# A graph-attention kernel: the broadcasts of node and type rows cut into halves, each half behind another product

## The chip, the cores and the metric

The kernel runs on 1 core of a Trainium2 chip. Times are device microseconds of one execution; the profile is of one execution on the same kind of chip. Engine names: PE is the matrix engine (PEld its weight loads), DVE the vector engine, ACT the scalar engine, POOL the GpSimd engine (which here issues the gathers), SP the sync engine (which here issues the other transfers).

## The reference, cut to what matters

One layer of graph attention over 3,125 nodes and 50,000 edges (sorted by destination), then a mixture of experts with 16 experts of which each node uses two. The change lies in the attention over the edges:

```python
Q = (enh @ Wq + bq); K = (enh @ Wk + bk); V = (enh @ Wv + bv)      # per node, 4 heads of 64
rel = rel_w[edge_relations]                                          # 64 types, 64 wide
mod_k = K[src] + 0.2 * rel[:, None, :]
scores = einsum('ehd,ehd->eh', Q[dst], mod_k) / 8
w = segment_softmax(scores, dst)
agg = segment_sum(w[:, :, None] * V[src], dst)
...
x = x + ffn(layernorm(x))                                            # top 2 of 16 experts
```

## The kernel before

The program has four stages: projections of all nodes (keys and values go to the table `kv_table` in device memory), the edge phase, the closing of the attention (output product and norms), and the experts. The change is in the edge phase alone.

**Units of the edge phase.** A step is 128 edges. Two steps are a pair (`p`, 220 of them), four steps a quad (`g`, 110), eight steps an oct (`o` or `m`, 55; `BATCHES` and `OCTS` are both 55), 32 steps a chunk (`ch`, 14), so that a chunk is four octs.

**What is done with an oct.** POOL gathers, for each step, 128 rows of keys and values (2 KB each, 256 KB for a step) from `kv_table` (`gather`, line 626; four gathers for a quad; it runs at most `DEPTH` = 4 quads ahead of `a_red`, the count of reduced quads). The one-hot matrices that PE needs are made by DVE from two rows of numbers that are broadcast over all 128 partitions: the destination of each edge within its node tile (`d_row`, two buffers; `node_hot`, line 855, makes `hot_t` of it) and the type of each edge (`t_row`, one buffer; `type_hot`, line 860, makes `hot_r`). A row for an oct is 1,024 numbers of 2 bytes, 2 KB on each partition, 256 KB in all. PE multiplies `hot_r` with the relation vectors (`relations`, line 1734), `hot_t` with the queries (`queries`, line 1722: six products for a pair), turns `hot_t` (`turn_hot`, line 1742), and sums weighted values (`sums`, line 1760). DVE adds the relation vectors to the keys (`add_relation`, line 868, one for a quad), multiplies keys and queries (`multiply`, line 875, one for a pair; it counts in `a_prod`), reduces to scores (`reduce`, line 881), adds sums into `acc` (`add_sums`, line 887), and once in a chunk takes maxima for the softmax. ACT weighs the values (line 1500).

**DVE's order in one oct** (lines 985 to 1024): `add_relation`, `type_hot` of the next oct, `multiply` 0, sums, `add_relation`, `multiply` 1, sums, `reduce`, `multiply` 2, sums, `multiply` 3, `node_hot` of the oct after the next, `reduce`, sums.

**What sets the order of the broadcasts.** SP issues them from one queue in program order, and a wait holds all that stands behind it. In the loop of lines 1310 to 1319 each turn issues the node row of oct `m`, once `node_hot` of oct `m-2` is done (`a_hot`), and then the type row of oct `m`, once `type_hot` of oct `m-1` is done (`a_typ`):

```python
def load_nodes(m):
    a_hot.wait(sp, m - 2)
    sp.dma_start(d_row[:, m % 2, :], bcast(d_rows[8 * m:8 * m + 8, :]...)).then_inc(s_dr[m % 2], 16)
def load_types(m):
    a_typ.wait(sp, m - 1)
    sp.dma_start(t_row[:, :], bcast(t_rows[8 * m:8 * m + 8, :]...)).then_inc(s_tr, 16)
```

`type_hot` of oct `m-1` runs near the start of oct `m-2`, and `node_hot` of oct `m-1` has run by then. So the type row of oct `m` and the node row of oct `m+1` leave together there, 512 KB. The type row is used about one oct later, the node row at the end of the next oct. Every fourth turn has four small loads more between the two (`load_breaks`, 24.5 KB each, for the maxima of a chunk).

Of the kernel before, what the change touches and what calls it, by code (L numbers as in the profile page):

```python
# [13 lines left out]
P = 128  # L14
# [29 lines left out]
BATCHES = OCTS  # L44
# [100 lines left out]
def build(nc, A, out):  # L145
    ctx = ExitStack()
    with ctx:
# [9 lines left out]
        def dram(name, shape, dt=F32):  # L157
            return nc.dram_tensor(name, shape, dt, kind="Internal").ap()

        def bcast(v, n=P):  # L160
            return v.partition_broadcast(n)
# [41 lines left out]
        d_rows = dram("d_rows", (STEPS, P), BF16)  # L203
        t_rows = dram("t_rows", (STEPS, P), BF16)
# [116 lines left out]
        def eb(name, shape, dt=F32):  # L321
# [4 lines left out]
        d_row = eb("d_row", [P, 2, 8 * P], BF16)  # L326
        t_row = eb("t_row", [P, 8 * P], BF16)
# [136 lines left out]
        s_dr = [sem(f"s_dr{i}") for i in range(2)]  # L464
        s_tr = sem("s_tr")
        s_bk = [sem(f"s_bk{i}") for i in range(2)]
        a_hot, a_typ, a_q, a_rel, a_add, a_prod, a_red = (
            Count(sem(n)) for n in ("a_hot", "a_typ", "a_q", "a_rel", "a_add", "a_prod", "a_red"))
# [238 lines left out]
        def _(v):  # L707
            c = Chain(v, s_dve)
# [144 lines left out]
            dve_at["brk"] = c.n  # L853

            def node_hot(m):
                v.wait_ge(s_dr[m % 2], 16 * (m // 2 + 1))
                b_tr.wait(v, m - HB_N)
                v.tensor_scalar(hot_t[:, m % HB_N, :], d_row[:, m % 2, :], part[:, 0:1], None, ALU.is_equal).then_inc(a_hot.sem, 1)

            def type_hot(m):  # L860
                v.wait_ge(s_tr, 16 * (m + 1))
                a_rel.wait(v, m - 1)
                v.tensor_scalar(hot_r[:, :], t_row[:, :], part_r[:, 0:1], None, ALU.is_equal).then_inc(a_typ.sem, 1)

# [120 lines left out]
            for o in range(LAST_OCT):  # L985
# [32 lines left out]
                if o + 2 < BATCHES:  # L1018
                    node_hot(o + 2)
# [254 lines left out]
        def _(sp):  # L1274
# [5 lines left out]
            for i in range(2):  # L1280
                sp.dma_start(rel[i * R:(i + 1) * R, :], A["rel_w"]).then_inc(s_rel, 16)

            def load_nodes(m):
                a_hot.wait(sp, m - 2)
                sp.dma_start(d_row[:, m % 2, :], bcast(d_rows[8 * m:8 * m + 8, :].rearrange("s c -> (s c)"))).then_inc(s_dr[m % 2], 16)

            def load_types(m):
                a_typ.wait(sp, m - 1)
                sp.dma_start(t_row[:, :], bcast(t_rows[8 * m:8 * m + 8, :].rearrange("s c -> (s c)"))).then_inc(s_tr, 16)

            def load_breaks(ch):
                m_dif.wait(sp, ch - 2)
# [4 lines left out]
            for t in range(NODE_TILES):  # L1297
                if t == ROWS_AT:
                    sp.wait_ge(s_dve, dve_at["rowst"])
                    for i, table in enumerate((t_rows, d_rows)):  # L1300
                        sp.dma_start(table.rearrange("(q p) c -> p q c", p=PP), rowst[:, i, :, :]).then_inc(s_rows, 16)
                if t == LOADS_AT:
                    sp.wait_ge(s_rows, 32)
                    load_types(0)
                    load_nodes(0)
                    load_nodes(1)
                s_kv.wait(sp, t)
                sp.dma_start(kv_table[t * P:(t + 1) * P, :], kvq[:, t % NS, :]).then_inc(s_kst[t % NS], 16)
            load_types(1)
            for m in range(2, BATCHES):  # L1310
                if m == BRK_AT:
                    sp.wait_ge(s_dve, dve_at["brk"])
                    sp.dma_start(b_rows.rearrange("(q p) c -> p q c", p=PP), brk_st[:, :, :]).then_inc(s_brk, 16)
                    sp.wait_ge(s_brk, 16)
                    load_breaks(0)
                if m % 4 == 2 and m > 4:
                    load_breaks(m // 4)
                load_nodes(m)
                load_types(m)
            assert CHUNKS == (BATCHES - 3) // 4 + 1  # L1320

            a_q.wait(sp, PAIRS - 1)
# [657 lines left out]
```

## Time and profile before

| | |
|---|---|
| runs | 1361.63 us median of 3 (1357.37 to 1373.97) |
| the profiled execution | 1365.43 us |
| its span | 1363.7 us |
| granted clock of PE over the span | 0.878 |
| edge phase in the span | about 95 to 845 us |
| DMA over the span | 215.77 MB, mean 158 GB/s |

The span runs from the first to the last instruction of the profile; 1.7 us of the execution lie around it. Busy times of an engine are sums over its instructions. "Idle before" is the time in which an engine stood still ahead of an instruction, and behind the arrow stands what ended it: an instruction that it waited for; "issue", where the profile shows nothing that was waited for; "remote", where the awaited semaphore rose at a time to which the profile has no instruction's end.

### The profile page before, as it was taken

To read this page: it belongs to the slowest core of one execution; us is meant where nothing else is said; L and a number is where in the kernel's file an instruction comes from. 1 tells how busy PE (TensorE), PEld (TensorE's weight loads), DVE (VectorE), ACT (ScalarE), POOL (GpSimd) and SP (SyncE) were. 2 spreads that over 40 slices of the span, in tenths; PEclk is the share of its full clock that TensorE was granted. 3 is DMA by queue.
4 is the path that set the end of the run, shared out by engine and by line. 5 is a ranking of instruction groups with operands and counts; after the bars stand their busy time and mean duration, and the time that the engine had idled before them with its cause. 6 is when DMAs were issued, how large, how long until landed. Compare 5 with 4: busy or idle time off the path is not lost.

```text
span 1363.7 us, 23897 instructions
## 1 busy us (share of the span) xinstructions
PE 1067.4 (78%) x7032; PEld 844.4 (62%) x7033; DVE 894.0 (66%) x1856; ACT 666.5 (49%) x2365; POOL 728.2 (53%) x714
## 2 busy tenths in 40 slices
PE   8977656767766677667676667799599999999997
PEld 3444444555545555455454455567389999999996
DVE  5666957777666776677677767989944444434443
ACT  5532547666656666576666658567511111111110
POOL 5465555555554655556555463666055555355653
PEclk9988778987778877788887888997699999999998
DMA  7266666666656656567665574602744443654332
GB/s 216 100 192 200 193 191 187 203 182 188 193 178 196 195 179 189 178 195 218 189 185 188 168 226 129 209 5 91 252 133 102 101 117 76 204 149 94 56 56 27
DMA packets 112993, 215.77 MB, mean 158 GB/s; under 512 B 19403, under 2 KB 57211, under 8 KB 112891
## 3 DMA queue, kind: packets, MB, share of 16 engines
q0 software_dynamic: 47488, 132.68, 35.1%
q1 hardware_dynamic: 59973, 80.16, 18.4%
q10 hardware_dynamic: 5430, 1.73, 0.6%
q8 instruction: 45, 0.74, 0.2%
q14 instruction: 57, 0.47, 0.1%
HBM read 191.96 MB, written 22.54 MB: 157 GB/s over the span
## 4 chain that ended last, share of the span: by engine, by line
PE 42%; DVE 17%; issue 15%; ACT 10%; another core or an unknown queue 7%; DMA 7%; DVEq 1%; POOL 1%; ACTq 0%; POOLq 0%; PEldq 0%
PE qe_ps L1918 10%; ACT wv L1500 8%; PE bank L1927 6%; PE qe_ps L1730 6%; DMA out<-room,slot_i 6%; PE bank L1770 4%; DVE ring L879 3%; PE bank L1918 3%; PE qe_ps L1770 2%; DVE ring L873 2%; PE qe_ps L1648 2%; DVE acc L891 1%; PE qe_ps L1835 1%; DVE score L885 1%
## 5 line engine op out<-in xcount | busy, mean ns | idle before, releaser
L630 POOL DMA_INDIRECT ring<-kv_table,src_idx x440 | 424.4, 965 | 344.9 <-DVE score L885 212.9
L1500 ACT ACTIVATE wv<-ring,wgt 128x64 f32<-128x64 f32 x1628 | 407.4, 337 | 73.2 <-remote 64.4
L1730 PE MATMUL qe_ps<-q,hot_t 128*128 x1320 | 229.3, 310 | 154.4 <-issue 103.5
L1730 PEld LDWEIGHTS qe_ps<-q,hot_t 128*128 128x128 bf16 x1320 | 132.3, 108 | 224.4 <-issue 197.1
L1770 PE MATMUL bank<-wv,hotf 128*128 128x260 f32 x588 | 182.1, 435 | 29.7 <-issue 22.3
L695 POOL DMA_INDIRECT out<-room,slot_i x64 | 122.4, 1913 | 153.3 <-DMA out<-room,slot_i 88.3
L1918 PEld LDWEIGHTS qe_ps<-xg_t,ring 128*128 128x128 f32 x1536 | 181.2, 192 | 11.1 <-issue 7.1
L1918 PE MATMUL qe_ps<-xg_t,ring 128*128 128x128 f32 x1536 | 182.2, 275 | 6.5 <-DVE ring L1231 5.8
L1619 ACT ACTIVATE act<-qe_ps 128x512 f32<-128x512 f32 x64 | 38.2, 597 | 300.7 <-PE qe_ps L1918 150.3
L879 DVE TENSOR_TENSOR ring<-ring,qe_ps 128x512 f32<-128x512 f32 x220 | 149.1, 678 | 48.5 <-remote 45.0
L1770 PEld LDWEIGHTS bank<-wv,hotf 128*128 128x128 f32 x588 | 118.4, 219 | 55.5 <-issue 29.6
L873 DVE TENSOR_TENSOR ring<-ring,bank 128x1024 f32<-128x1024 f32 x110 | 133.3, 1212 | 22.4 <-remote 14.0
L885 DVE TENSOR_REDUCE score<-ring 128x16 f32<-128x1024 f32 x110 | 133.4, 1213 | 0.2
L1494 ACT ACTIVATE hotf<-bank 128x512 f32<-128x512 bf16 x110 | 60.8, 593 | 147.2 <-remote 102.8
L1927 PE MATMUL bank<-ring 128*128 x512 | 121.0, 379 | 0.0
L891 DVE TENSOR_TENSOR acc<-acc,bank 128x260 f32 x147 | 61.4, 418 | 72.8 <-remote 65.8
L1231 DVE COPY ring<-ring 128x2048 f32 x64 | 79.1, 1237 | 42.8 <-issue 39.9
L1770 PE MATMUL qe_ps<-wv,hotf 128*128 128x260 f32 x292 | 94.2, 448 | 9.5 <-issue 5.0
L1927 PEld LDWEIGHTS bank<-ring 128*128 128x128 f32 x512 | 92.3, 190 | 10.1 <-issue 0.2
L689 POOL DMA_INDIRECT ring<-x_table,slot_i x64 | 75.3, 1177 | 34.1 <-issue 18.9
L1770 PEld LDWEIGHTS qe_ps<-wv,hotf 128*128 128x128 f32 x292 | 60.3, 225 | 22.4 <-issue 8.2
L1252 DVE TENSOR_TENSOR ring<-act,qe_ps 128x512 f32<-128x512 f32 x32 | 22.0, 688 | 71.5 <-ACT act L1619 61.5
(339 smaller groups left out, 1493.6 us busy)
## 6 DMA issues: line engine op xcount, KB each, us to landing
ring<-in_w SPq DMA_DIRECT2D x48, 512.0 KB, 6.9
t_row<-t_rows SPq DMA_DIRECT2D x55, 256.0 KB
d_row<-d_rows SPq DMA_DIRECT2D x55, 256.0 KB
ring<-kv_table,src_idx POOLq DMA_INDIRECT x440
kv_table<-ring SPq DMA_DIRECT2D x25, 256.0 KB, 2.0
out<-acc SPq DMA_DIRECT2D x26, 128.0 KB, 1.7
x_table<-ring SPq DMA_DIRECT2D x26, 128.0 KB, 1.9
ring<-in_x SPq DMA_DIRECT2D x12, 256.0 KB, 8.8
```

What stands on the lines that cost most here:

```text
L630: pool.indirect_dma_start(ring[:, u, place(g) * D:(place(g) + 2) * D], None, kv_table, bass.IndirectOffsetOnAxis(ap=src_idx[:, 4 * g + u:4 ...
L689: pool.indirect_dma_start(xg[:, b % XB, :], None, x3_table, bass.IndirectOffsetOnAxis(ap=slot_i[:, b:b + 1], axis=0)).then_inc(s_xg[b % XB ...
L695: pool.indirect_dma_start(out, bass.IndirectOffsetOnAxis(ap=slot_i[:, b:b + 1], axis=0), y_st[:, b % YB, :], None, compute_op=ALU.add).the ...
L873: v.tensor_tensor(k, k, rel_ps[:, at:at + 4 * HD].rearrange("p (u d) -> p u d", u=4).unsqueeze(2).to_broadcast([P, 4, H, HD]), ALU.add).th ...
L879: v.tensor_tensor(k, k, q_ps[p % AHEAD].rearrange("p (u c) -> p u c", u=2), ALU.mult).then_inc(a_prod.sem, 1)
L885: v.tensor_reduce(s, by_head(k_rows(g)), AX.X, ALU.add).then_inc(a_red.sem, 1)
L1231: v.tensor_copy(w_block[:, b % 2, :], w[:, 0:2 * KC * HID]).then_inc(f_cw.sem, 1)
L1500: ins = act.activation(wv[:, g % WV_N, u, h, 0:HD], v_rows(g)[:, u, h * HD:(h + 1) * HD], ACT.Copy, scale=w[:, col:col + 1])
L1730: ins = pe.matmul(q_ps[p % AHEAD][:, u * D:(u + 1) * D], hot_t[:, p // 4 % HB_N, hot_cols(p, u)], tile_of(q3, q_tiles[p % 4])[:, k * D:(k ...
L1770: ins = pe.matmul(task_bank(("sum", p))[:, 0:H * HB], hotf[:, g % HF_N, u, :], wv[:, g % WV_N, u, :, :].rearrange("p h d -> p (h d)"), sta ...
L1918: ins = pe.matmul(bank[1 + 2 * m + i][:, h * P:(h + 1) * P], w_block[:, i, at:at + P], xg_t[:, i, c * P:(c + 1) * P], start=(c == 0), stop ...
L1927: ins = pe.matmul(bank[6 + i][:, 0:D], hid_t[:, i, c * P:(c + 1) * P], w[:, at:at + D], start=(c == 0), stop=(c == HC - 1))
```

## The change

Each row is broadcast in two halves of 512 numbers, 128 KB each, so 220 transfers stand where 110 stood; the waits of `type_hot` and `node_hot` count both halves. The order on SP is new: in the turn of oct `m` the type row of oct `m` comes first, its second half behind the first product of oct `m-2` (`a_prod`, pair `4(m-2)`), and then the halves of the node row of oct `m+1`, behind the third and the fourth product of the same oct. The node row of oct 2 is moved ahead of the loop. The bytes are the same.

```diff
@@ -853,12 +853,12 @@
             dve_at["brk"] = c.n
 
             def node_hot(m):
-                v.wait_ge(s_dr[m % 2], 16 * (m // 2 + 1))
+                v.wait_ge(s_dr[m % 2], 32 * (m // 2 + 1))
                 b_tr.wait(v, m - HB_N)
                 v.tensor_scalar(hot_t[:, m % HB_N, :], d_row[:, m % 2, :], part[:, 0:1], None, ALU.is_equal).then_inc(a_hot.sem, 1)
 
             def type_hot(m):
-                v.wait_ge(s_tr, 16 * (m + 1))
+                v.wait_ge(s_tr, 32 * (m + 1))
                 a_rel.wait(v, m - 1)
                 v.tensor_scalar(hot_r[:, :], t_row[:, :], part_r[:, 0:1], None, ALU.is_equal).then_inc(a_typ.sem, 1)
 
@@ -1280,13 +1280,13 @@
             for i in range(2):
                 sp.dma_start(rel[i * R:(i + 1) * R, :], A["rel_w"]).then_inc(s_rel, 16)
 
-            def load_nodes(m):
+            def load_nodes(m, h):
                 a_hot.wait(sp, m - 2)
-                sp.dma_start(d_row[:, m % 2, :], bcast(d_rows[8 * m:8 * m + 8, :].rearrange("s c -> (s c)"))).then_inc(s_dr[m % 2], 16)
-
-            def load_types(m):
+                sp.dma_start(d_row[:, m % 2, h * 4 * P:(h + 1) * 4 * P], bcast(d_rows[8 * m + 4 * h:8 * m + 4 * h + 4, :].rearrange("s c -> (s c)"))).then_inc(s_dr[m % 2], 16)
+
+            def load_types(m, h):
                 a_typ.wait(sp, m - 1)
-                sp.dma_start(t_row[:, :], bcast(t_rows[8 * m:8 * m + 8, :].rearrange("s c -> (s c)"))).then_inc(s_tr, 16)
+                sp.dma_start(t_row[:, h * 4 * P:(h + 1) * 4 * P], bcast(t_rows[8 * m + 4 * h:8 * m + 4 * h + 4, :].rearrange("s c -> (s c)"))).then_inc(s_tr, 16)
 
             def load_breaks(ch):
                 m_dif.wait(sp, ch - 2)
@@ -1301,12 +1301,16 @@
                         sp.dma_start(table.rearrange("(q p) c -> p q c", p=PP), rowst[:, i, :, :]).then_inc(s_rows, 16)
                 if t == LOADS_AT:
                     sp.wait_ge(s_rows, 32)
-                    load_types(0)
-                    load_nodes(0)
-                    load_nodes(1)
+                    for h in range(2):
+                        load_types(0, h)
+                    for h in range(4):
+                        load_nodes(h // 2, h % 2)
                 s_kv.wait(sp, t)
                 sp.dma_start(kv_table[t * P:(t + 1) * P, :], kvq[:, t % NS, :]).then_inc(s_kst[t % NS], 16)
-            load_types(1)
+            for h in range(2):
+                load_types(1, h)
+            for h in range(2):
+                load_nodes(2, h)
             for m in range(2, BATCHES):
                 if m == BRK_AT:
                     sp.wait_ge(s_dve, dve_at["brk"])
@@ -1315,8 +1319,13 @@
                     load_breaks(0)
                 if m % 4 == 2 and m > 4:
                     load_breaks(m // 4)
-                load_nodes(m)
-                load_types(m)
+                load_types(m, 0)
+                a_prod.wait(sp, 4 * (m - 2))
+                load_types(m, 1)
+                if m + 1 < BATCHES:
+                    for h in range(2):
+                        a_prod.wait(sp, 4 * (m - 2) + 2 + h)
+                        load_nodes(m + 1, h)
             assert CHUNKS == (BATCHES - 3) // 4 + 1
 
             a_q.wait(sp, PAIRS - 1)
```

SP's queue ahead of the loop and in its first turns, before (`s_rows` tells that the rows stand in device memory, `x2` that a row stands for two alike):

```order
L1289 DMA t_row<-t_rows 128x1024 [waits s_rows]
L1285 DMA d_row<-d_rows 128x1024 x2
L1308 DMA kv_table<-ring 128x512 [waits s_kv] x2
L1289 DMA t_row<-t_rows 128x1024 [waits a_typ]
L1285 DMA d_row<-d_rows 128x1024 [waits a_hot]
```

The same place now:

```order
L1289 DMA t_row<-t_rows 128x512 [waits s_rows]
L1289 DMA t_row<-t_rows 128x512
L1285 DMA d_row<-d_rows 128x512 x4
L1309 DMA kv_table<-ring 128x512 [waits s_kv] x2
L1289 DMA t_row<-t_rows 128x512 [waits a_typ] x2
L1285 DMA d_row<-d_rows 128x512 [waits a_hot] x2
L1289 DMA t_row<-t_rows 128x512 [waits a_typ]
L1289 DMA t_row<-t_rows 128x512 [waits a_typ,a_prod]
L1285 DMA d_row<-d_rows 128x512 [waits a_hot,a_prod] x2
```

Ahead of the first oct six transfers stand where three stood, and the waits for products begin with the type row of oct 2.

SP's queue in the middle of the loop, at a turn with the small loads of a chunk (`brk`), before:

```order
L1285 DMA d_row<-d_rows 128x1024 [waits a_hot]
L1289 DMA t_row<-t_rows 128x1024 [waits a_typ]
L1295 DMA brk<-b_rows 32x392 [waits m_dif]
L1295 DMA brk<-b_rows 32x392 x3
L1285 DMA d_row<-d_rows 128x1024 [waits a_hot]
```

The same place now:

```order
L1289 DMA t_row<-t_rows 128x512 [waits a_typ]
L1289 DMA t_row<-t_rows 128x512 [waits a_typ,a_prod]
L1285 DMA d_row<-d_rows 128x512 [waits a_hot,a_prod] x2
L1295 DMA brk<-b_rows 32x392 [waits m_dif]
L1295 DMA brk<-b_rows 32x392 x3
L1289 DMA t_row<-t_rows 128x512 [waits a_typ]
```

The small loads stood between the type row and the node row that leave together; now they stand behind the second half of that node row, so behind the fourth product. On DVE, POOL, PE and ACT the instructions and their order are the same in both kernels.

## Rows read from the trace of the kernel before

**Rows 1.** Stretches: length, busy PE, PEld, DVE, ACT, POOL, clock, DMA share, GB/s.

```profile
95.00:845.00 750.00, 513.43 (x3428) 378.21 (x3428) 545.37 (x1004) 469.11 (x1842) 413.96 (x430) 0.82 0.62 190
```

**Rows 2.** Waits in 160 to 830 us: total, times, longest.

```profile
POOL ring L630 <- DVE score L885: 192.0, 46, 8.3
PEld qe_ps L1730 <- issue: 178.7, 134, 4.1
...
DVE acc L891 <- remote: 81.3, 19, 7.7
...
DVE ring L879 <- remote: 45.0, 12, 7.9
...
DVE ring L873 <- remote: 14.0, 3, 12.5
```

**Rows 3.** Groups by line, 160 to 830 us: busy, mean ns, idle before.

```profile
L630 POOL DMA_INDIRECT ring<-kv_table,src_idx x383 | 368.9, 963 | 301.8 <-DVE score L885 192.0 <-issue 99.3 <-ACT wv L1500 10.6
...
L858 DVE TENSOR_SCALAR hot_t<-d_row,part 128x1024 bf16<-128x1024 bf16 x48 | 23.7, 493 | 0.0
L863 DVE TENSOR_SCALAR hot_r<-t_row,part_r 128x1024 bf16<-128x1024 bf16 x48 | 23.3, 485 | 0.0
```

**Rows 4.** Timeline of POOL: one run of twelve gathers, and the next run's start.

```profile
500.77 0.94 POOL L630 DMA_INDIRECT ring<-kv_table,src_idx  x1 [7.97 <-DVE score L885]
...
514.80 0.95 POOL L630 DMA_INDIRECT ring<-kv_table,src_idx  x1 [0.30 <-issue]
519.41 0.94 POOL L630 DMA_INDIRECT ring<-kv_table,src_idx  x1 [3.67 <-DVE score L885]
```

**Rows 5.** Timeline of PE and DVE at the end of that run.

```profile
512.24 0.27 PE L1730 MATMUL qe_ps<-q,hot_t 128*128 x1 [0.44 <-issue]
514.34 0.27 PE L1730 MATMUL qe_ps<-q,hot_t 128*128 x1 [1.84 <-issue]
...
516.60 0.42 DVE L891 TENSOR_TENSOR acc<-acc,qe_ps 128x260 f32 x1 [6.27 <-remote]
...
517.93 0.60 PE L1730 MATMUL qe_ps<-q,hot_t 128*128 x2 [1.07 <-issue]
```

**Rows 6.** Timeline of SP: the two broadcasts of an oct.

```profile
505.44 0.32 SPq L1289 DMA_DIRECT2D t_row<-t_rows  x1
505.80 0.44 SPq L1285 DMA_DIRECT2D d_row<-d_rows  x1
```

**Rows 7.** Stretches (columns as in rows 1) behind these broadcasts, and at the next run's end.

```profile
509.00:511.00 2.00, 2.00 (x26) 1.63 (x25) 1.33 (x2) 0.60 (x3) 1.44 (x2) 0.82 1.02 354
535.00:537.00 2.00, 0.68 (x2) 0.39 (x2) 0.69 (x1) 0.00 (x0) 0.59 (x1) 0.50 0.92 307
537.00:539.00 2.00, 1.92 (x8) 1.49 (x8) 1.75 (x3) 1.63 (x5) 0.00 (x0) 0.50 0.77 297
```

**Rows 8.** Timeline of SP, POOL and PE at that next run's end.

```profile
533.97 0.42 SPq L1285 DMA_DIRECT2D d_row<-d_rows  x1
534.64 0.95 POOL L630 DMA_INDIRECT ring<-kv_table,src_idx  x1 [0.30 <-issue]
...
537.08 1.44 PE L1730 MATMUL qe_ps<-q,hot_t 128*128 x6 [0.80 <-issue]
```

**Rows 9.** Waits of SP's queue.

```profile
SPq L1289 <- DVE hot_r L863: 286.2, 21, 19.6
```

**Rows 10.** Timeline of DVE: one of the shortest octs, from type_hot to type_hot.

```profile
577.56 0.48 DVE L863 TENSOR_SCALAR hot_r<-t_row,part_r 128x1024 bf16<-128x1024 bf16 x1
577.96 0.68 DVE L879 TENSOR_TENSOR ring<-ring,qe_ps 128x512 f32<-128x512 f32 x1
...
587.06 0.48 DVE L863 TENSOR_SCALAR hot_r<-t_row,part_r 128x1024 bf16<-128x1024 bf16 x1
```

**Rows 11.** The page, last part: issues of DMAs, KB each, us to landing.

```profile
ring<-in_x SPq DMA_DIRECT2D x12, 256.0 KB, 8.8
...
ring<-kv_table SPq DMA_DIRECT2D x1, 128.0 KB, 4.3
```

## The prediction

> **What bounds the kernel now.** I read the stretches first, then the waits, then the timeline at one place. The edge phase takes 750 of the 1363.7 us, with DVE busy for 545, PE for 513, POOL for 414 and the DMA engines at 0.62 [rows 1]: nothing is full there, so the phase is made of waits. The list of waits shows a circle. POOL waits 192.0 us, in 46 pieces, for a reduction on DVE; DVE stands 81.3 us ahead of `add_sums` and 45.0 us ahead of `multiply`, both of which take results of PE; and weight loads of PE stand 178.7 us at "issue", with nothing that the profile shows they waited for [rows 2]. What is not in that circle matters most here. `node_hot` and `type_hot`, the two readers of the broadcast rows, have 0.0 us of idle time before 48 instructions each [rows 3]: no row is ever late. And `add_relation`, the one instruction of DVE that waits for a gather, stood 14.0 us in three pieces [rows 2], so gathers are not late either.
>
> The timeline tells what PE's "issue" is. POOL issues twelve gathers in a row, from 500.77 to 514.80, one each 1.28 us (14.03 us by 11 steps), the last done at 515.75; it then stands 3.67 us until a reduction [rows 4]. Late in this run PE's products come one at a time: of the six of one pair, the first starts at 512.24, the next 2.1 us later, and only from 517.93 do they come at full pace; DVE, which needs sums of PE, stands 6.27 us [rows 5]. So PE slows late in a run of gathers, DVE then waits for PE, POOL gets its four quads ahead and waits for DVE, PE recovers, and it begins again.
>
> Does this slow stretch hang on the transfers, which the change could ease, or on POOL's issuing, which it doesn't touch? The next run tells. Its last broadcast leaves at 533.97 and its last gather at 534.64, done at 535.59. PE runs six products in 1.44 us from 537.08, 1.5 us after POOL's last [rows 8], while the DMA engines still move 297 GB/s from 537 to 539, nearly the 307 of the 2 us before; in those same two stretches PE's busy time is 0.68 us, then 1.92 [rows 7]. In the first run the distance from POOL's end to full pace is 2.2 us. PE's recovery follows the end of POOL's run, and full DMA engines beside it don't hold it.
>
> **The change part by part.** The sum is made against the profiled execution, 1365.4 us.
>
> *More issues on SP.* 110 more transfers at 0.32 to 0.44 us each [rows 6] are 35 to 48 us on SP. SP waits 286.2 us at this very place for `type_hot` [rows 9], so it has the room: 0. Without that cover it would be 48.
>
> *The type row.* Its first half leaves when the whole row left; the second waits for the first product of the oct. In one of the shortest octs `type_hot` starts at 577.56, the product at 577.96 and it ends at 578.64; the next `type_hot` starts at 587.06 [rows 10]. The second half so has 8.4 us to land. A load of 128 KB landed in 4.3 us, one of 256 KB in a crowd of others in 8.8 [rows 11]. At 4.3 nothing waits; at 8.8 each of some 14 such short octs (one in a chunk) would wait 0.4 us, 6 us in all. Nothing in the profile speaks for a gain below nothing at this wait, which is 0.0 now. I take 0, by the row of the same size. Behind a late `type_hot` would stand the first product of the oct on DVE, and PE's `relations`.
>
> *The node row.* Its halves leave behind the third and the fourth product of oct m-2 and are read at the end of oct m-1, a whole oct (9.5 us at least [rows 10]) later. Where PE's slow stretch delays the fourth product, SP's queue stands; behind it are the type row of the next turn, which waits for a `type_hot` that itself stands behind that product on DVE, and the small loads for the maxima, which are used more than two octs later. So 0, and no second wait behind it.
>
> *Less crowding at the start of an oct.* Behind the two broadcasts of 505.44 and 505.80 [rows 6] the engines reach 354 GB/s [rows 7], against the 205 that POOL's pace asks for (262,144 B by 1.28 us). 512 KB at 354 GB/s push the gathers behind them back by 1.5 us. Half of it, the node row, now moves 5 us or more down the oct. What that can be worth on the path is bounded by the waits for gathers: at most the 14.0 us [rows 2], at least nothing, as POOL is up to four quads ahead. I take 0, by the timeline, in which DVE stands for PE.
>
> *The first octs.* Six issues stand where three stood ahead of the first oct: at most 3 x 0.44 = 1.3 us, I take 1.
>
> *A rule weighed.* Rows 3 show that no row is waited for. The Trainium skill, "DMA: Bandwidth & Descriptors" (section "Anatomy of one DMA"), gives each transfer a fixed cost of about 2.0 us beside its bytes, which speaks against halves: 110 more would be 220 us if they lay end to end on the path. By that the time would be near 1585; by the row all of it lies beside other work. No run here shows a half landing.
>
> The sum: 1365.4 + 0 + 0 + 0 + 0 + 1 = 1366.4 for a profiled execution. The runs' median is 3.8 us under the profiled one, so 1362.6; I say 1362.
>
> **The rivals.**
>
> *Faster: the slow stretches end with the landing of the gathers, and the broadcasts delay it.* For it speaks that both stretches end within a few us of the run's last landing, and that 354 GB/s behind the broadcasts is far over POOL's pace. Against it speaks 537 to 539 us, with full engines and PE at full pace. Price: 1.5 us for 512 KB, half of it moved away, at the 46 waits of POOL [rows 2]: 46 x 0.75 = 34 us, so 1328. The Trainium skill, "DMA: Bandwidth & Descriptors" (section "Issuing engines are not separate DMA queues"), says that transfers of all issuing engines share the same 16 engines; by that the broadcasts do take room from the gathers, and rows 7 agree with their 354, but they also show that this room is not what PE lacks.
>
> *Slower: the second half of the type row comes late.* Place: `type_hot` at the start of an oct, whose first product and whose `relations` stand behind it. It decides from a landing over 8.4 us on. For it speaks the 8.8 us of a 256 KB load [rows 11] and that the half is queued while gathers run; against it, the 4.3 us, and 0.0 us of waiting now at a slack only 0.6 us longer. With landings at 10.4 us, 2.0 us in each of 14 short octs: 28 us, so 1390.
>
> *The spread doesn't happen.* The first product ends 1.1 us after `type_hot` starts [rows 10], so the type halves leave almost together, as the whole row did, and only the node halves move. The time is then again 1362, which is in the forecast.
>
> **How the numbers follow.** No change: 0.78, with its own range from 1347 (1361.6 less the 14.0 of the gathers) to 1376 (1361.6 plus 6, plus 1.3, plus half the spread of the runs shown, 8.3, rounded down). Faster by the first rival: 0.13, at 1328. Slower by the second: 0.09, at 1390. About 2% is what a measurement of this kernel can tell from no change, 1334 to 1389; so faster 0.13, same 0.78, slower 0.09. The range, 1340 to 1380, holds the forecast's case whole, and of each rival its weak end alone (less than its full price), since each rival left out at its price is about one in ten.
>
> **What would show it.** Right: `node_hot` and `type_hot` still with about 0 us of idle time; POOL's runs of gathers as long as now, PE's slow products late in them and their end 1.5 to 2.2 us after POOL's last; SP with four issues in an oct, two 0.6 us apart at its start and two some 4 to 6 us later; the edge phase within 15 us of 750. Wrong on the fast side: PE's "issue" total of 178.7 well down, with shorter stops of DVE ahead of `add_sums`. Wrong on the slow side: idle time ahead of `type_hot` ended by the DMA of `t_row`, and PE's `relations` behind it. A runs' pattern that changes by itself (fewer or more gathers in a run) with neither of these would say that I missed what sets the rhythm.

## The result, and the profile after

The changed kernel takes 1378.17 us (median of 15 runs, 1373.22 to 1390.46) where the kernel before, run beside it, takes 1369.87 (15 runs, 1357.37 to 1383.46): a ratio of 1.0091, 95% interval 1.0060 to 1.0122. Ratios count fast runs alone, which leaves out three of these 15 (1378.55 to 1383.46), so this one lies over the 1.0061 of the two medians. The forecast was no change, 1362 us; the kernel became slower by 0.9%, which is less than the 2% of the chances, but a loss, and the forecast missed it. That 1378.17 lies within the stated 1340 to 1380 is the width of that range and no merit of the sum, which has no term for this loss.

The profiled execution of the changed kernel took 1383.38 us (span 1381.6), 18 us over the one of before. That is 5 above the median of its own runs, and the one of before lies 4 below its own, so about half of the difference between the two traces is ordinary spread.

The edge phase in the changed kernel, as stretches (columns as in [rows 1]), first the same 95 to 845 us, then a stretch of equal work, from `type_hot` of oct 10 to `type_hot` of oct 50:

```profile
95.00:845.00 750.00, 513.78 (x3323) 375.49 (x3322) 525.93 (x965) 450.39 (x1769) 401.53 (x419) 0.80 0.61 185
229.80:806.46 576.66, 399.32 (x2600) 297.43 (x2600) 405.50 (x751) 367.91 (x1481) 307.70 (x321) 0.81 0.61 185
```

The same forty octs in the kernel before, with its total of POOL's waits for a reduction there:

```profile
222.35:784.38 562.03, 386.30 (x2592) 289.12 (x2593) 406.31 (x751) 367.67 (x1479) 308.33 (x321) 0.82 0.62 189
...
POOL ring L630 <- DVE score L885: 160.9, 39, 8.0
```

The work of DVE and POOL is the same to the instruction (751 and 321), and so is the time that it takes: DVE 406.3 and 405.5 us, POOL 308.3 and 307.7. The stretch is 14.6 us longer, and POOL's idle time in it, stretch less busy time, grew from 253.7 to 269.0, by 15.3. PE is the exception: its busy time grew by 13.0 us, from 386.3 to 399.3, at nearly the same number of records (2592 and 2600) and a granted clock of 0.82 and 0.81. So the same 15 us can be read as longer pauses of POOL and DVE or as slower products of PE; this pair of traces doesn't say which comes first. What ended POOL's pauses, in the changed kernel over these forty octs, and then the waits of [rows 2] over 160 to 830 us:

```profile
POOL ring L630 <- DVE score L885: 182.7, 40, 8.0
...
POOL ring L630 <- DVE score L885: 211.9, 46, 8.3
PEld qe_ps L1739 <- issue: 127.8, 109, 4.0
DVE acc L891 <- remote: 98.0, 19, 7.8
DVE ring L879 <- remote: 38.6, 10, 7.9
```

POOL's wait for DVE's reduction is 21.8 us longer in the forty octs, at the same number of pauses (39 and 40). In the longer window DVE stands 98.0 us ahead of `add_sums` (before: 81.3). The other two members of the circle of [rows 2] are shorter there: the weight loads of the queries stand 127.8 us at "issue" (before: 178.7), DVE ahead of `multiply` 38.6 (before: 45.0). Other weight loads stand longer instead: over all their lines in the forty octs "issue" adds up to 223 us before and 225 now. The readers of the rows, over 160 to 830 us, answer to [rows 3]:

```profile
L873 DVE TENSOR_TENSOR ring<-ring,bank 128x1024 f32<-128x1024 f32 x93 | 112.7, 1211 | 12.4 <-remote 12.4
...
L858 DVE TENSOR_SCALAR hot_t<-d_row,part 128x1024 bf16<-128x1024 bf16 x46 | 22.6, 491 | 0.0
L863 DVE TENSOR_SCALAR hot_r<-t_row,part_r 128x1024 bf16<-128x1024 bf16 x46 | 22.4, 487 | 0.0
```

No half is late: both stand at 0.0 us of idle time, as before, and the wait for gathers (L873) is 12.4 us, against 14.0.

One run of POOL and the pauses around it, which answers to [rows 4]:

```profile
571.93 0.94 POOL L630 DMA_INDIRECT ring<-kv_table,src_idx  x1 [7.86 <-DVE score L885]
...
585.96 0.95 POOL L630 DMA_INDIRECT ring<-kv_table,src_idx  x1 [0.30 <-issue]
591.89 0.94 POOL L630 DMA_INDIRECT ring<-kv_table,src_idx  x1 [4.99 <-DVE score L885]
```

The run has its twelve gathers in 14.03 us (585.96 less 571.93), as before. The pause behind it is 4.99 us where [rows 4] had 3.67. PE late in this run and behind it (the answer to [rows 5]), and SP's issues in this oct (to [rows 6]):

```profile
581.88 0.38 PE L1779 MATMUL bank<-wv,hotf 128*128 128x260 f32 x1 [1.05 <-issue]
583.31 0.59 PE L1779 MATMUL bank<-wv,hotf 128*128 128x260 f32 x1 [1.05 <-issue]
585.40 0.59 PE L1779 MATMUL bank<-wv,hotf 128*128 128x260 f32 x1 [1.49 <-issue]
586.81 0.17 PE L1797 MATMUL qe_ps<-frow,ones 128*128 128x4 f32 x1 [0.82 <-issue]
588.20 0.17 PE L1797 MATMUL qe_ps<-frow,ones 128*128 128x4 f32 x1 [1.22 <-issue]
588.92 1.45 PE L1739 MATMUL qe_ps<-q,hot_t 128*128 x6 [0.55 <-issue]
...
572.28 1.25 SPq L1285 DMA_DIRECT2D d_row<-d_rows  x2
576.59 1.12 SPq L1289 DMA_DIRECT2D t_row<-t_rows  x2
581.51 0.32 SPq L1285 DMA_DIRECT2D d_row<-d_rows  x1
590.12 0.32 SPq L1285 DMA_DIRECT2D d_row<-d_rows  x1
```

The slow stretch is there as before, and ends 2.0 us behind POOL's last gather (588.92 less 586.91), within the 1.5 to 2.2 of the two runs before. Of SP's four issues in this oct the first three stand where the prediction had put them (the first node half 4.9 us behind the type halves); the second node half follows 8.6 us after the first, as the fourth product stands behind the slow stretch. So the trace shows that no row is waited for, and that POOL's pauses are longer in this pair of traces. It doesn't show why.

### The profile page after: what moved, and what is told of

The parts are those of the page before. It is cut to its first block, busy times and chain, and to the rows that moved or that the text cites. A ratio compares the mean times of both kernels' runs of the same rounds, so it can differ in the third digit from the quotient of the medians.

```text
span 1381.6 us, 24164 instructions
## 1 busy us (share of the span) xinstructions
PE 1087.9 (79%) x7032; PEld 857.5 (62%) x7033; DVE 893.8 (65%) x1856; ACT 665.6 (48%) x2365; POOL 720.4 (52%) x714
## 4 chain that ended last, share of the span: by engine, by line
PE 45%; ACT 16%; DVE 13%; another core or an unknown queue 12%; issue 10%; DMA 1%; DVEq 1%; POOL 0%; SPq 0%; POOLq 0%; ACTq 0%; PEldq 0%
ACT wv L1509 13%; PE qe_ps L1927 12%; PE bank L1936 8%; PE qe_ps L1739 5%; PE bank L1927 4%; PE bank L1779 4%; DVE ring L879 2%; PE qe_ps L1779 2%; ACT hotf L1503 2%; PE qe_ps L1657 1%; PE qe_ps L1844 1%; PE bank L1754 1%; PE bank L1657 1%; PE qe_ps L1916 1%
## 5 line engine op out<-in xcount | busy, mean ns | idle before, releaser
L1739 PE MATMUL qe_ps<-q,hot_t 128*128 x1320 | 226.3, 311 | 116.9 <-issue 70.4
L1779 PE MATMUL bank<-wv,hotf 128*128 128x260 f32 x588 | 197.7, 465 | 30.2 <-issue 24.3
L695 POOL DMA_INDIRECT out<-room,slot_i x64 | 119.3, 1865 | 154.5 <-DMA out<-room,slot_i 90.6
L1779 PEld LDWEIGHTS bank<-wv,hotf 128*128 128x128 f32 x588 | 127.9, 236 | 60.7 <-issue 33.2
L873 DVE TENSOR_TENSOR ring<-ring,bank 128x1024 f32<-128x1024 f32 x110 | 133.2, 1211 | 18.6 <-remote 12.4
L689 POOL DMA_INDIRECT ring<-x_table,slot_i x64 | 71.3, 1115 | 34.1 <-issue 18.9
## 6 DMA issues: line engine op xcount, KB each, us to landing
ring<-in_w SPq DMA_DIRECT2D x48, 512.0 KB, 6.4
```

What stands on the lines that cost most here:

```text
L695: pool.indirect_dma_start(out, bass.IndirectOffsetOnAxis(ap=slot_i[:, b:b + 1], axis=0), y_st[:, b % YB, :], None, compute_op=ALU.add).the ...
L873: v.tensor_tensor(k, k, rel_ps[:, at:at + 4 * HD].rearrange("p (u d) -> p u d", u=4).unsqueeze(2).to_broadcast([P, 4, H, HD]), ALU.add).th ...
L1739: ins = pe.matmul(q_ps[p % AHEAD][:, u * D:(u + 1) * D], hot_t[:, p // 4 % HB_N, hot_cols(p, u)], tile_of(q3, q_tiles[p % 4])[:, k * D:(k ...
L1779: ins = pe.matmul(task_bank(("sum", p))[:, 0:H * HB], hotf[:, g % HF_N, u, :], wv[:, g % WV_N, u, :, :].rearrange("p h d -> p (h d)"), sta ...
```

## The experiments

Each kernel ran beside the kernel before on the same chip, in five groups. The groups differ: the kernel before takes 1399.37 us beside the first four kernels, 1403.47 beside the second four, 1371.3 beside the next seven (two groups, of three and four), and 1399.16 beside the last three. So ratios are compared, and first of all within a group. Of each edit the lines that matter are shown; counts, buffers and semaphores that follow from them are left out.

### The parts by themselves

`halves`: both rows in halves, in the order and behind the waits of the kernel before. Against the changed kernel:

```diff
-            for h in range(2):
-                load_nodes(2, h)
             for m in range(2, BATCHES):
...
-                load_types(m, 0)
-                a_prod.wait(sp, 4 * (m - 2))
-                load_types(m, 1)
-                if m + 1 < BATCHES:
-                    for h in range(2):
-                        a_prod.wait(sp, 4 * (m - 2) + 2 + h)
-                        load_nodes(m + 1, h)
+                for h in range(2):
+                    load_nodes(m, h)
+                for h in range(2):
+                    load_types(m, h)
```

> Both rows cut into halves as in the changed kernel, but issued in the order and behind the waits of before (both halves of a row together, nothing waits for a product). Theory 'size': twice as many transfers of half the size cost the 0.9%, then about 1.009 of before. Theory 'place': what costs is where in POOL's run of gathers the rows are moved, then 1.000 within 0.3%.

Measured: 1405.74 us, ratio 1.0025 (0.9996 to 1.0053).

`order`: whole rows in the new order. Against the kernel before:

```diff
+            load_nodes(2)
             for m in range(2, BATCHES):
...
-                load_nodes(m)
                 load_types(m)
+                if m + 1 < BATCHES:
+                    a_prod.wait(sp, 4 * (m - 2) + 2)
+                    load_nodes(m + 1)
```

> Whole rows, but in the order of the changed kernel: the type row behind type_hot alone, then the node row of the next oct behind the third product. Theory 'place': about 1.009 of before, POOL's waits between its runs as in the changed kernel (7.9, 5.1 and 4.1 us against 7.0, 3.6 and 5.6). Theory 'size': 1.000 within 0.3%.

Measured: 1399.50 us, 1.0006 (0.9984 to 1.0028).

`nonode`: the kernel before with no node rows after the first two, so that `node_hot` works on old rows.

```diff
-                v.wait_ge(s_dr[m % 2], 16 * (m // 2 + 1))
+                if m < 2:
+                    v.wait_ge(s_dr[m % 2], 16 * (m // 2 + 1))
...
-                load_nodes(m)
                 load_types(m)
```

> Left out: all broadcasts of node rows after the first two, and the waits for them, so that node_hot works on old rows; half of the broadcast bytes are gone, all instructions of the other engines stay. The theory of the prediction (PE's slow stretch hangs on POOL's issuing alone): 1.000 within 0.5%. Theory 'traffic' (what the broadcasts move eats into the time that PE runs at full pace in a run of gathers): clearly faster, by 1% or more, with PE's slow stretches starting later in a run.

Measured: 1392.70 us, 0.9952 (0.9933 to 0.9972).

`double`: the kernel before with each node row broadcast a second time, into a buffer that nothing reads.

```diff
                 load_nodes(m)
+                if m < BATCHES - 4:
+                    sp.dma_start(d_dup[:, :], bcast(d_rows[8 * m:8 * m + 8, :]...)).then_inc(s_dup, 16)
                 load_types(m)
+                if m < BATCHES - 4:
+                    sp.wait_ge(s_dup, 16 * (m - 1))
```

> Each node row broadcast twice, the second time into a buffer that nobody reads; SP waits for it at the end of the turn. The theory of the prediction: 1.000 within 0.5%. Theory 'traffic': slower by 1% or more, with PE's slow stretches starting earlier in a run.

Measured: 1398.15 us, 1.0008 (0.9981 to 1.0035).

Bytes are out of it as far as adding them goes: a quarter of a megabyte more in each of 49 octs costs nothing that can be seen. Taking all node rows away, transfers, bytes and waits, gives 0.5%. But neither part of the change shows its 0.9% either, the order nothing, the halves 0.25% with an interval that holds zero. The kernel before is slower in this group, so the next question was whether the change costs anything there.

### The change again, and its rows one at a time

`after_again` is the changed kernel, `before_again` the kernel before, for a trace in this group.

> The changed kernel once more, on the chip on which the next kernels run, since the four runs before this one were on a chip on which the kernel before takes 1399 us, not 1370. Theory 'part of the change' (what the change does costs time on every chip): ratio to the kernel before 1.006 to 1.012 again. Theory 'two rhythms' (POOL, DVE and PE turn in a circle that has a short and a long rhythm; a small shift of the transfers decides which one holds; on a chip where the kernel before is already in the long one nothing is left to lose): 1.006 to 1.012 only on a chip where the kernel before takes about 1370 us, and 0.998 to 1.004 on one where it takes about 1400.

Measured: 1411.18 us, 1.0068 (1.0041 to 1.0095).

> The kernel before, unchanged, for its trace on this chip; ratio 1.00 by every theory, within 0.4%. Theory 'two rhythms': on a chip of about 1400 us POOL's pauses ahead of the runs of a chunk are already those of the changed kernel's profile (7.9, 5.1 and 4.1 us), on a chip of about 1370 they are the shorter ones (7.0, 3.6 and 5.6 us). Theory 'part of the change': the shorter ones on every chip.

Measured: 1402.04 us, 1.0005 (0.9974 to 1.0037). Its trace over the same forty octs (stretch, then POOL's wait):

```profile
228.43:820.52 592.09, 402.65 (x2594) 298.38 (x2595) 406.34 (x752) 367.09 (x1479) 308.71 (x321) 0.80 0.58 180
...
POOL ring L630 <- DVE score L885: 197.5, 40, 8.1
```

And `after_again` over its forty octs:

```profile
235.29:829.22 593.93, 396.69 (x2600) 293.60 (x2600) 406.85 (x751) 368.50 (x1480) 308.28 (x321) 0.80 0.59 179
...
POOL ring L630 <- DVE score L885: 185.6, 38, 8.5
```

Here the changed kernel's stretch is only 1.8 us longer, and POOL's wait in it is 11.9 us shorter, so the longer wait of the first pair of traces is not seen again. `order_late`, a kernel of a later group that loses nothing (0.9987), shows how far single traces go apart:

```profile
226.62:799.86 573.24, 390.63 (x2600) 291.61 (x2600) 405.55 (x751) 368.12 (x1481) 309.25 (x321) 0.82 0.61 186
```

That is 11.2 us over the 562.03 of the first trace, without a loss. What both pairs share is that the time is lost in the edge phase: from the first `type_hot` to the last it takes 761.5 us before and 784.2 after in the first pair, 801.7 and 808.9 in the second, while the rest of the span doesn't grow.

`type_halves`: the changed kernel with the node row whole, behind the third product.

```diff
-                    for h in range(2):
-                        a_prod.wait(sp, 4 * (m - 2) + 2 + h)
-                        load_nodes(m + 1, h)
+                    a_prod.wait(sp, 4 * (m - 2) + 2)
+                    load_nodes(m + 1)
```

> The changed kernel with the node row whole again (one transfer behind the third product); the type row still in halves, the second behind the first product. Theory 'part of the change', with the type halves as the part: the whole loss, 1.006 to 1.012. With the node halves as the part: 0.997 to 1.003. Theory 'two rhythms': whatever after_again shows on this chip, within 0.4%.

Measured: 1406.33 us, 1.0032 (1.0005 to 1.0058).

`node_halves`: the changed kernel with the type row whole.

```diff
-                load_types(m, 0)
-                a_prod.wait(sp, 4 * (m - 2))
-                load_types(m, 1)
+                load_types(m)
```

> The changed kernel with the type row whole again (one transfer at the head of the turn); the node row still in halves, behind the third and the fourth product. Theory 'part of the change', with the node halves as the part: the whole loss, 1.006 to 1.012. With the type halves as the part: 0.997 to 1.003. Theory 'two rhythms': whatever after_again shows on this chip, within 0.4%.

Measured: 1409.47 us, 1.0051 (1.0023 to 1.0079).

The theory of two rhythms falls. In this group the kernel before already has the long pauses (197.5 us in these octs, more than the changed kernel's 182.7 in the first comparison), and the change still costs 0.7%. Each row's halves carry a part, 0.3 and 0.5%, and together they are 0.8%, which is the 0.7% of both within the intervals. So the loss goes with the cutting, in this group as in the first comparison. What two pieces more in an oct do should show larger with fourteen.

### Fourteen more transfers

`eighths`: the changed kernel with each half in four pieces of 128 numbers; `eighths_old`: the same pieces in `halves`, that is in the order of before. The node row's edit, the type row's is alike:

```diff
-                sp.dma_start(d_row[:, m % 2, h * 4 * P:(h + 1) * 4 * P], ...).then_inc(s_dr[m % 2], 16)
+                for k in range(4 * h, 4 * h + 4):
+                    sp.dma_start(d_row[:, m % 2, k * P:(k + 1) * P], bcast(d_rows[8 * m + k:8 * m + k + 1, :]...)).then_inc(s_dr[m % 2], 16)
```

> The changed kernel with each half cut into four pieces of 128 numbers (32 KB), at the same places: 16 transfers in an oct where the changed kernel has 4 and the kernel before 2. Theory 'count' (each transfer of SP beside POOL's gathers costs the circle something, whatever its size; 2 more in an oct cost 0.7 to 0.9%): 14 more cost 7 times that, ratio 1.05 to 1.06. Theory 'place' (the cost comes from when the halves move, not from how many pieces): 1.004 to 1.012, as after_again. Theory of the prediction (SP's transfers are beside the circle): 0.997 to 1.003.

Measured: 1406.71 us, 1.0259 (1.0189 to 1.0329).

> The same 16 pieces of 128 numbers, in the order and behind the waits of the kernel before (all at the head of the turn, node row first). Theory 'count': 7 times the 0.25% of halves at the least, and as much as eighths at the most: 1.018 to 1.06. Theory 'place': 0.999 to 1.005. Theory of the prediction: 0.997 to 1.003.

Measured: 1398.99 us, 1.0209 (1.0150 to 1.0269).

`small_extra`: the kernel before with fourteen small broadcasts that nothing reads.

```diff
                 load_types(m)
+                if m < BATCHES - 4:
+                    if m > 2:
+                        sp.wait_ge(s_dup, 224 * (m - 2))
+                    for k in range(14):
+                        sp.dma_start(d_dup[:, k, :], bcast(d_rows[8 * m + k % 8, :P // 2])).then_inc(s_dup, 16)
```

> The kernel before with 14 more broadcasts in each of 49 octs, each of 64 numbers (16 KB), into a buffer that nothing reads, at the end of SP's turn; the rows themselves whole and where they were. Theory 'count': the cost is in the transfers as such, so as eighths_old, 1.018 to 1.06. Theory 'late rows' (pieces cost because an engine waits for the last of them, though the profile puts the wait elsewhere): 0.997 to 1.004, as nothing waits for these.

Measured: 1387.78 us, 1.0145 (1.0075 to 1.0216).

More transfers cost, at the new places, at the old ones, and where no engine waits for them; in the traces of all three `node_hot` and `type_hot` stand at 0.0 us of idle time. In the old order the cost is in proportion to that of `halves` (seven times its 0.25% is 1.8%, and 2.1% was measured); in the new order it is less than in proportion to that of the changed kernel (2.6%, not 5).

### What of a transfer costs

`one_part` is `small_extra` with the transfer `d_dup[0:1, k, :]` from one row, without the broadcast: 128 bytes to one partition, and a wait of SP for the last of them behind the loop. `one_issue` is `small_extra` with one transfer in place of the loop:

```diff
-                    for k in range(14):
-                        sp.dma_start(d_dup[:, k, :], bcast(d_rows[8 * m + k % 8, :P // 2])).then_inc(s_dup, 16)
+                    sp.dma_start(d_dup[:, :, :], bcast(d_rows[8 * m - 8:8 * m + 6, :P // 2])).then_inc(s_dup, 16)
```

> As small_extra (14 more transfers in each of 49 octs, into a buffer that nothing reads), but each to a single partition, 128 bytes, so 14 times one packet and not 14 times 128. Theory 'issues' (a transfer costs by its issue on SP and its completion): as small_extra, 1.008 to 1.022. Theory 'packets' (it costs by the packets that the DMA engines carry between those of the gathers): 0.997 to 1.004.

Measured: 1398.91 us, 1.0187 (1.0153 to 1.0221).

> The packets and bytes of small_extra (14 pieces of 128 bytes on 128 partitions) in one more transfer in each of 49 octs, not 14. Theory 'issues': a fourteenth of small_extra's cost, 0.998 to 1.004. Theory 'packets': as small_extra, 1.008 to 1.022.

Measured: 1375.44 us, 1.0005 (0.9971 to 1.0039).

What these two added to SP's queue, on the page (the queue's packets and bytes, then the issues), first of `one_part`:

```profile
q1 hardware_dynamic: 61345, 80.25, 18.4%
...
d_dup<-d_rows SPq DMA_DIRECT2D x686, 0.1 KB
```

and of `one_issue`:

```profile
q1 hardware_dynamic: 148565, 91.40, 23.2%
...
d_dup<-d_rows SPq DMA_DIRECT2D x49, 224.0 KB
```

The queue of `one_issue` carries 87,220 packets and 11 MB more than that of `one_part`, and it costs nothing that can be measured; `one_part`, with 686 issues of 128 bytes, costs 25.6 us, with both readers at 0.0 us of idle time in its trace too. This is the clearest pair of the study, from one group and one reference: the cost hangs on how many transfers SP issues and completes, not on their packets or bytes. Which of the two, the issue or the completion, these runs don't part.

### Place

`halves_order`: the changed kernel without the splitting waits.

```diff
-                load_types(m, 0)
-                a_prod.wait(sp, 4 * (m - 2))
-                load_types(m, 1)
+                for h in range(2):
+                    load_types(m, h)
                 if m + 1 < BATCHES:
+                    a_prod.wait(sp, 4 * (m - 2) + 2)
                     for h in range(2):
-                        a_prod.wait(sp, 4 * (m - 2) + 2 + h)
                         load_nodes(m + 1, h)
```

> The changed kernel's halves and its order, without the splitting waits: both type halves at the head of the turn, both node halves behind the third product. Theory 'spread' (what the changed kernel loses beyond halves comes from each half standing behind a product of its own): 1.000 to 1.005, as halves. Theory 'order with halves' (it comes from the new order once the rows are in pieces): 1.006 to 1.010, as the changed kernel.

Measured: 1378.08 us, 1.0059 (1.0030 to 1.0088).

`order_late`: `order` with `a_prod.wait(sp, 4 * (m - 2) + 3)`, so the node row behind the fourth product.

> Whole rows in the changed kernel's order, the node row behind the fourth product and not the third. Theory 'late place' (a transfer behind the fourth product falls on the start of POOL's next run and lengthens it): 1.004 to 1.007. Theories 'spread' and 'packets': 0.997 to 1.003, as order.

Measured: 1371.73 us, 0.9987 (0.9961 to 1.0013).

`halves_again` is `halves` once more.

> The kernel halves once more (both rows in halves, order and waits of the kernel before). Theory 'number' (110 more transfers cost the same wherever they stand): on a chip where the kernel before takes about 1370 us, 1.006 to 1.010, as the changed kernel there; on one of about 1400, 1.002 to 1.007. Theory 'number and place' (the old order is the cheaper one): 1.000 to 1.005 on either.

Measured: 1405.97 us, 1.0042 (1.0017 to 1.0067).

`one_part_late`: `order` with the fourteen transfers of `one_part` behind the node row.

> Whole rows in the changed kernel's order, and the 14 transfers of 128 bytes of one_part behind the node row, that is behind the third product and not at the head of SP's turn. Theory 'number': 1.015 to 1.022, as one_part. Theory 'number and place': more than one_part by the ratio of the changed kernel to halves, 1.025 or over.

Measured: 1417.25 us, 1.0128 (1.0091 to 1.0165).

Whole rows cost the same at the three places tried, and fourteen small transfers cost no more behind the third product than at the head of the turn (less, if anything, in another group, and a little less than 'number' had given). The dearer-place theory is refuted in the form that it had; `halves_order` lies between the ranges of its two theories and decides nothing. What remains for place is small and unsure: the halves cost 0.25 and 0.42% in the old order, 0.59% in the new one, 0.68 and 0.91% with the splitting waits. The points rise, but the intervals of neighbours overlap, and the groups differ.

### The conclusion the other way round

`merged`: type row and node row of an oct interleaved in one table, one transfer of 512 KB in an oct, 55 transfers fewer than before. The main lines:

```diff
+        tdrows = dram("tdrows", (STEPS, 2, P), BF16)
+        td_row = eb("td_row", [P, 2, 8, 2, P], BF16)
...
             def load_nodes(m):
                 a_hot.wait(sp, m - 2)
+                a_typ.wait(sp, m - 2)
+                sp.dma_start(td_row[:, m % 2]..., bcast(tdrows[8 * m:8 * m + 8]...)).then_inc(s_dr[m % 2], 16)
```

> One transfer of 512 KB in an oct where the kernel before has two of 256 KB: type row and node row of an oct stand interleaved by step in one table and land together in one tile of two buffers; both readers read runs of 128 numbers of it. 54 transfers fewer, the same bytes. Theory 'number': 54 times 29 to 100 ns less, so 0.996 to 0.999. Theory of the prediction: 0.998 to 1.002.

Measured: 1397.31 us, 0.9994 (0.9966 to 1.0021). By 29 ns a transfer it would gain 1.6 us, 0.1%, which is inside the interval: neither for nor against. By its lower end it gains at most 4.8 us, 86 ns a transfer; but its readers and their waits are changed as well. No complete version beats the kernel before; `nonode`, which leaves the node rows out, shows that all that hangs on them, bytes, transfers and waits, is worth about 0.5%.

## Why the prediction was wrong

**What bounds the phase: right as far as the runs show it.** The loss lies in the edge phase, in which no reader waits for a row. That POOL's wait for DVE carries it is seen in the first pair of traces and not in the second. PE's slow stretch still ends 2.0 us behind POOL's last gather in the run shown. That bytes beside it don't matter was the forecast's main claim, and `double` (1.0008) and `one_issue` (1.0005) bear it out.

**More issues on SP: this step failed.** It priced 110 more transfers by SP's own time, found 286.2 us of waiting there [rows 9], and wrote 0. SP did have the room. But a transfer issued on SP also costs the edge phase some time, and no row of before shows that. The cost for one more transfer is the loss (ratio less 1, times the median of before) by the number added:

| kernel | more transfers | loss, us | ns each |
|---|---|---|---|
| changed | 110 | 12.5 | 113 |
| after_again | 110 | 9.5 | 87 |
| halves_order | 110 | 8.1 | 74 |
| halves, halves_again | 110 | 3.5, 5.9 | 32, 53 |
| type_halves, node_halves | 55 | 4.5, 7.2 | 82, 130 |
| eighths, eighths_old | 770 | 35.5, 28.7 | 46, 37 |
| small_extra | 686 | 19.9 | 29 |
| one_part, one_part_late | 686 | 25.6, 17.9 | 37, 26 |
| double, one_issue | 49 | 1.1, 0.7 | 23, 14 |

By the kernels with many transfers, 26 to 46 ns each, the 110 of the change cost 2.9 to 5.1 us. `halves` lies near that; the changed kernel loses 9.5 and 12.5 (8.3 by the medians of the first comparison). So the number alone accounts for a quarter to a half of the loss by the points; the interval of 52 to 121 ns for `after_again` shows how loose that is. Whether the rest is place, or whether the first two transfers more in an oct cost more than the later ones, stays open. `double` and `one_issue`, with one more in an oct, speak against the second, though the ends of their intervals allow 100 and 109 ns.

How a transfer costs time is open too. PE's granted clock, as a mean over the runs, is lower where the loss is clear: 0.872 before against 0.857, 0.866 and 0.867 in `eighths`, `eighths_old` and `small_extra`; 0.870 against 0.862 in `one_part`, and 0.869 in `one_issue`; 0.862 against 0.854 in `after_again`. The tie is not tight, as `order`, which loses nothing, has 0.860 against 0.863. Whether PE runs slower because the clock fell, or the clock fell because PE stood longer, no run parts.

**The rule that was weighed.** The Trainium skill, "DMA: Bandwidth & Descriptors" (section "Anatomy of one DMA"), charges each transfer a fixed part beside its bytes; it gives the figure for transfers issued by GpSimd, and these are issued by SP. Its direction was right, the cost goes with the number; its 2.0 us is not what the path feels here, which is 14 to 130 ns by the table. The prediction laid the 2.0 us end to end, got 220 us, and dropped the rule with the figure, instead of keeping a small price for each transfer between the two. The Trainium skill, "Perfetto Trace Analysis" (section "DMA Optimizations"), advises to batch small transfers into larger ones, for the sake of throughput. Fourteen pieces in one transfer at 1.0005 against fourteen transfers at 1.0145 (in another group) agree with it in direction, though the DMA engines are not full here (a share of 0.62 [rows 1]), while two rows in one (`merged`) gave nothing to be measured.

**Less crowding at the start of an oct: right,** 0; the wait for gathers went from 14.0 to 12.4 us only. **The type row and the node row: right,** 0.0 us of idle time at both.

**The first octs:** 1 us was allowed for; within a loss of 9 to 13 it can't be told apart.

**A sum.** The upper end of the range for no change adds up to 1377.2 (1361.6 + 6 + 1.3 + 8.3), where the prediction has 1376; nothing else hangs on it.

**The rivals.** The faster one fell with `double` and with PE's unchanged recovery. The slower one came nearer in its direction, 1390 against 1378, but its place is wrong: nothing waits for the type row.

**The signs.** "The edge phase within 15 us of 750" failed: from the first `type_hot` to the last it is 22.7 us longer in the first pair of profiles. "Two some 4 to 6 us later" held for one of the two node halves in the oct shown; the other came 13.5 us after the first issue. The mark of the fast side, PE's "issue" total of 178.7 well down, is there at that line (127.8) in a kernel that is slower: it is the total of one line, and over all weight loads it hardly moved. The last sign came true in the first pair of traces: POOL's pauses changed by themselves, with no row late, which the prediction had named as the mark of something missed.

## What to carry to other kernels

An issue on an idle queue is not free because the queue is idle: beside a circle that nothing covers, price every transfer added at some tens of ns on the path (26 to 46 here where many were added), whatever its size, and cut a transfer only where a reader's idle time shows that it waits for it. Where all readers of a row stand at 0.0 us of idle time, halves have nothing to win. And a loss that is too small to find is found by multiplying its suspected cause: two transfers more were lost in the spread, fourteen were plain, and a pair of kernels, one with many issues of few packets, one with few issues of many, told which property counts.

## What was not expected of the hardware

In PE's slow stretch shown here SP's issues go at PE's pace. The timeline of `one_part`, where SP has many issues in such a stretch (PE's weight loads and products, then SP):

```profile
512.02 0.10 PEld L1747 LDWEIGHTS bank<-rel_b,hot_r 128*128 128x128 bf16 x1 [0.45 <-issue]
512.73 0.19 PE L1747 MATMUL bank<-rel_b,hot_r 128*128 128x64 bf16 x1 [1.04 <-issue]
514.12 0.10 PEld L1747 LDWEIGHTS bank<-rel_a,hot_r 128*128 128x128 bf16 x1 [2.00 <-issue]
514.14 0.19 PE L1747 MATMUL bank<-rel_a,hot_r 128*128 128x64 bf16 x1 [1.22 <-issue]
514.86 0.10 PEld L1747 LDWEIGHTS bank<-rel_b,hot_r 128*128 128x128 bf16 x1 [0.65 <-issue]
...
511.28 0.71 SPq L1326 DMA_DIRECT2D d_dup<-d_rows  x1
512.69 0.01 SPq L1326 DMA_DIRECT2D d_dup<-d_rows  x1
513.39 0.70 SPq L1326 DMA_DIRECT2D d_dup<-d_rows  x1
514.10 1.41 SPq L1326 DMA_DIRECT2D d_dup<-d_rows  x2
```

Both engines start on the same marks, 0.70 us apart: 512.0, 512.7, 513.4, 514.1, 514.8. At 513.39 only SP starts one, and PE goes on at the next mark. Among all steps of 1.3 to 1.5 us between two starts of PE in 200 to 800 us, 34 of 51 have an SP issue at the mark that PE left out, against 3 of 37 in the kernel before (counted from the start times in the two traces). That looks as if an issue of SP took a turn from PE, but the marks that PE did take say otherwise: of the 148 steps of 0.6 to 0.8 us in the same stretch of `one_part`, 98 have an SP issue within 0.1 us of the mark, the same two thirds; in `eighths_old` it is 39 of 63 marks left out and 95 of 134 taken. Where SP issues little, the cases are few: 8 of 41 and none of 174 in the changed kernel, 4 of 47 and 3 of 177 in `after_again`. So the common pace is shown; what sets it, and whether SP's issues take anything from PE, is not.

The other surprise is how much the groups differ: the same kernel before took about 1370 us in some of them and 1399 to 1403 in the others; the granted clock is 0.878 in a profile of the first kind and 0.863 in one of the second. Whether that is the chip isn't shown: two groups with the same chip number on record took 1403.47 and 1371.33. POOL's wait for DVE's reductions in the same forty octs is 160.9 us in the one trace and 197.5 in the other, so much of that difference lies in these pauses.
